# Ten small tables of a recommendation tower: landing the raw tables under their lower parts, and looking five of them up in fp32 in the first round

## The edit

The three staging areas are gone. A raw tile over all ten tables is laid over the lower parts: `table_raw` is given up before `table_lo` is made, so both have the same place, and the difference is written over the raw table. No table load waits for another. Tables 0, 1, 3, 5 and 7 (by their number among the ten) are looked up in round 0 straight from the raw fp32 table, eight fp32 matmuls each, and are split at the end of round 0. The two gathers that waited for staging areas wait no longer; the placing of the dense features moves from after table 1 to the end of round 0, and the order of the first loads changes. Rounds 1 to 7 are as before.

```diff
-STAGINGS = 3
+RAW_AT_FIRST = (0, 1, 3, 5, 7)
...
+        with nc.sbuf_tensor("table_raw", [TP, X, M, D], fp32) as table_raw:
+            pass
         table_lo = sb("table_lo", [TP, X, M, D], fp32r)
...
+        split_order = [x for x in range(X) if x not in RAW_AT_FIRST] + list(RAW_AT_FIRST)
+        raw = [table_raw[:, x] for x in range(X)]
...
             def load_table(x):
-                a = area_of(x)
-                if x >= STAGINGS:
-                    sp.wait_ge(table_lo_ready, x - STAGINGS + 1)
...
-                    sp.dma_start(staging[a][part], source[part]).then_inc(table_landed[a], DMA)
+                    sp.dma_start(raw[x][part], source[part]).then_inc(table_landed[x], DMA)
...
             sp.dma_start(ids_sb[:, 0:1], ids_p[:, 0:1]).then_inc(ids_landed[0], DMA)
+            load_ids_wide(0)
             load_table(0)
-            load_ids_wide(0)
             load_table(1)
+            load_ids_wide(1)
             load_table(2)
-            sp.dma_start(ids_sb[:, 1:], ids_p[:, 1:]).then_inc(ids_landed[1], DMA)
...
+            load_table(5)
+            sp.dma_start(ids_sb[:, 1:], ids_p[:, 1:]).then_inc(ids_landed[1], DMA)
+            load_table(6)
             load_ids_wide(3)
...
+            load_table(9)
+            load_dense(0)
             load_ids_wide(5)
...
-                elif c == 8:
-                    pool.wait_ge(table_lo_ready, 8)
-                elif c == 10:
-                    pool.wait_ge(table_lo_ready, 9)
...
# ScalarE
-            prepare_table(0)
-            prepare_table(1)
+            prepare_table(2)
             for i in range(PAIRS):
                 for x in range(X):
-                    if i == 0 and x + 2 < X:
-                        prepare_table(x + 2)
+                    if i == 0 and x in (1, 3, 5, 7):
+                        prepare_table(split_order[x // 2 + 1])
                     place(i, x)
...
+                if i == 0:
+                    place_dense(i)
+                    prepare_table(0)
+                    prepare_table(1)
                 turn(i, 5)
+                if i == 0:
+                    prepare_table(3)
...
                 turn(i, 6)
...
+                if i == 0:
+                    prepare_table(5)
                 turn(i, 7)
+                if i == 0:
+                    prepare_table(7)
...
# VectorE
             def prepare_table(x):
-                dve.wait_ge(table_hi_ready, x + 1)
+                dve.wait_ge(table_hi_ready, split_order.index(x) + 1)
+                if x in RAW_AT_FIRST:
+                    dve.wait_ge(looked_up, x + 1)
...
             for x in range(X):
-                prepare_table(x)
+                if x not in RAW_AT_FIRST:
+                    prepare_table(x)
                 build_onehot(0, x)
...
+                if i == 0:
+                    prepare_table(0)
+                    prepare_table(1)
                 if i + 1 < PAIRS:
                     build_onehot(i + 1, 0)
                     build_onehot(i + 1, 1)
                 move_gram(i, 0)
                 if i == 0:
+                    prepare_table(3)
...
                 move_gram(i, 2)
+                if i == 0:
+                    prepare_table(5)
+                    prepare_table(7)
                 move_gram(i, 3)
...
# TensorE
+                    if i == 0 and x in RAW_AT_FIRST:
+                        pe.wait_ge(table_landed[x], 2 * DMA)
+                    elif i == 0 or (i == 1 and x in RAW_AT_FIRST):
+                        pe.wait_ge(table_lo_ready, split_order.index(x) + 1)
...
                 for m in range(*part_of):
+                    if i == 0 and x in RAW_AT_FIRST:
+                        last = nc.tensor.matmul(look_ps[x % 2][:], raw[x][:, m, :], onehot[:, x % ONEHOTS, m, :].bitcast(fp32),
+                                                start=(m == 0), stop=(m == M - 1))
+                        continue
```

More of the change, by code:

```diff
@@ L117, in dlrm_tower @@
         ids_wide_landed = [sem(f"ids_wide_landed{r}") for r in range(IDS_BUFFERS)]
-        table_landed = [sem(f"table_landed{a}") for a in range(STAGINGS)]
+        table_landed = [sem(f"table_landed{x}") for x in range(X)]
         table_hi_ready = sem("table_hi_ready")
@@ L184, in load_table @@
             def load_table(x):
-                a = area_of(x)
-                if x >= STAGINGS:
-                    sp.wait_ge(table_lo_ready, x - STAGINGS + 1)
-                source = table[ON_CHIP[x]].rearrange("(p m) d -> p (m d)", m=M)
+                source = table[ON_CHIP[x]].rearrange("(p m) d -> p m d", m=M)
                 for part in (slice(0, split_at), slice(split_at, TP)):
-                    sp.dma_start(staging[a][part], source[part]).then_inc(table_landed[a], DMA)
+                    sp.dma_start(raw[x][part], source[part]).then_inc(table_landed[x], DMA)
             def load_ids_wide(w):
@@ L225, in _ @@
             sp.dma_start(ids_sb[:, 0:1], ids_p[:, 0:1]).then_inc(ids_landed[0], DMA)
+            load_ids_wide(0)
             load_table(0)
-            load_ids_wide(0)
             load_table(1)
+            load_ids_wide(1)
             load_table(2)
-            sp.dma_start(ids_sb[:, 1:], ids_p[:, 1:]).then_inc(ids_landed[1], DMA)
-            load_ids_wide(1)
             load_table(3)
@@ L234, in _ @@
             load_table(4)
+            load_table(5)
+            sp.dma_start(ids_sb[:, 1:], ids_p[:, 1:]).then_inc(ids_landed[1], DMA)
+            load_table(6)
             load_ids_wide(3)
[L236 to L239, removed]
             load_table(7)
             load_table(8)
+            load_ids_wide(4)
+            load_table(9)
+            load_dense(0)
             load_ids_wide(5)
-            load_table(9)
             for k in (KT, KT - 1, 0, 1, 2):
@@ L295, in _ @@
             nc.gpsimd.iota(row_id[:], pattern=[[1, M]], base=0, channel_multiplier=M).then_inc(row_id_ready, 1)
+            nc.gpsimd.memset(ident[:], 0.0).then_inc(ident_zeroed, 1)
+            pool.wait_ge(ident_zeroed, 1)
+            nc.gpsimd.affine_select(out=ident[:], in_=ident[:], compare_op=ALU.not_equal, fill=1.0, base=0,
+                                    pattern=[[-1, P]], channel_multiplier=1).then_inc(ident_ready, 1)
             pool.wait_ge(ids_landed[0], DMA)
@@ L298, in _ @@
                 gather(c)
[L299 to L303, removed]
             pool.wait_ge(ids_landed[1], DMA)
@@ L313, in prepare_table @@
             def prepare_table(x):
-                act.wait_ge(table_landed[area_of(x)], (x // STAGINGS + 1) * 2 * DMA)
-                copy(table_hi[:, x].rearrange("p m d -> p (m d)"), staging[area_of(x)]).then_inc(table_hi_ready, 1)
+                act.wait_ge(table_landed[x], 2 * DMA)
+                copy(table_hi[:, x], raw[x]).then_inc(table_hi_ready, 1)
             def place(i, x):
@@ L370, in _ @@
                             relu2(i - 2, 0)
-                        place_dense(i)
+                        if i:
+                            place_dense(i)
                     elif x == 3:
@@ L414, in prepare_table @@
             def prepare_table(x):
-                dve.wait_ge(table_hi_ready, x + 1)
-                nc.vector.tensor_tensor(table_lo[:, x].rearrange("p m d -> p (m d)"), staging[area_of(x)],
-                                        table_hi[:, x].rearrange("p m d -> p (m d)").bitcast(fp32),
-                                        ALU.subtract).then_inc(table_lo_ready, 1)
+                dve.wait_ge(table_hi_ready, split_order.index(x) + 1)
+                if x in RAW_AT_FIRST:
+                    dve.wait_ge(looked_up, x + 1)
+                nc.vector.tensor_tensor(table_lo[:, x], raw[x], table_hi[:, x].bitcast(fp32), ALU.subtract).then_inc(table_lo_ready, 1)
             def build_onehot(i, x):
@@ L524, in look_up @@
                 if part_of[0] == 0:
-                    if i == 0:
-                        pe.wait_ge(table_lo_ready, x + 1)
+                    if i == 0 and x in RAW_AT_FIRST:
+                        pe.wait_ge(table_landed[x], 2 * DMA)
+                    elif i == 0 or (i == 1 and x in RAW_AT_FIRST):
+                        pe.wait_ge(table_lo_ready, split_order.index(x) + 1)
                     pe.wait_ge(onehot_ready, n + 1)
```

## The computation

```python
e = jnp.stack([tbl_0[ids[:, 0]], ..., tbl_25[ids[:, 25]]], axis=1)     # (2048, 26, 128) fp32
sd = jnp.einsum('bfd,bd->bf', e, dense)
ss = jnp.einsum('bfd,bgd->bfg', e, e)
z = jnp.concatenate([dense, sd, ss[:, iu, ju]], axis=1)                # iu, ju: upper triangle, k=1
h = jnp.maximum(jnp.concatenate([z, dense], axis=1) @ W_top1 + b_top1, 0.0)
h = jnp.maximum(h @ W_top2 + b_top2, 0.0)
return h @ W_top3
```

## Where the time went without the edit

| | before |
|---|---|
| median of three runs | 376.12 us (374.26 to 381.46) |
| the profiled execution | 376.4 us, span 374.6 us |
| TensorE matmul busy | 337.2 us, 90% |
| VectorE busy | 228.6 us, 61% |
| ScalarE busy | 167.2 us, 45% |
| GpSimd busy | 250.5 us, 67% |
| DMA | 46.33 MB, 124 GB/s over the span |
| TensorE matmul busy, 0 to 60 us | 38.7 us |
| last gather issued | 329.68 us |
| last transpose starts | 343.7 us |

### One profiled run, no edit

How to read it: one execution, slowest core, us unless ns; L and a number is a source line. 1 busy time by engine, 2 the same in 40 slices (tenths; PEclk the granted TensorE clock), 3 DMA queues, 4 the chain that set the end, 5 groups by cost and what they waited for, 6 DMA issues and landing times.

```text
span 374.6 us, 13505 instructions
## 1 busy us (share of the span) xinstructions
PE 337.2 (90%) x6176; PEld 308.4 (82%) x6176; DVE 228.6 (61%) x162; ACT 167.2 (45%) x228; POOL 250.5 (67%) x263
## 2 busy tenths in 40 slices
PE   0768787799989999999999999999999999998696
PEld 0658666789878999989889988898898988897684
DVE  2869954996357916795367915894377816871121
ACT  2355662365334742465254642375154633565021
POOL 6878877777777777777777777777777777720000
PEclk9996999999999999999999999999999999999899
DMA  6998942757256443655257443745276534700210
GB/s 162 256 247 201 308 115 77 194 119 123 65 159 139 117 92 91 182 115 118 62 155 150 114 88 117 164 107 119 53 172 133 118 79 143 130 26 3 98 40 0
DMA packets 37540, 46.33 MB, mean 124 GB/s; under 512 B 18570, under 2 KB 30474, under 8 KB 37484
## 3 DMA queue, kind: packets, MB, share of 16 engines
q1 hardware_dynamic: 23156, 27.29, 30.2%
q0 software_dynamic: 8192, 16.79, 17.8%
q10 hardware_dynamic: 6136, 1.39, 1.8%
HBM read 38.36 MB, written 7.09 MB: 121 GB/s over the span
## 4 chain that ended last, share of the span: by engine, by line
PE 77%; DVE 9%; issue 4%; DMA 4%; ACT 3%; ACTq 1%; SPq 1%; DVEq 0%
PE look_ps L532 35%; PE gram_ps L559 12%; PE mlp_ps L578 12%; DVE onehot L427 7%; PE turn_ps L543 7%; PE mlp_ps L586 6%; ACT vecs L311 2%; DMA dots<-in_dense_t 2%; DMA rows<-in_tbl 2%; PE mlp_ps L593 1%; ACTq L342 1%; PE look_ps L663 1%; PE look_ps L696 1%; DVE w_lo L463 1%; PE mlp_ps L673 1%
## 5 line engine op out<-in xcount | busy, mean ns | idle before, releaser
L290 POOL DMA_INDIRECT rows<-in_tbl,ids_sb x256 | 249.4, 974 | 79.3 <-issue 76.3
L427 DVE TENSOR_TENSOR onehot<-ids_wide,row_ps 125x2048 fp32r<-125x2048 int32 x80 | 180.3, 2282 | 36.2 <-PE look_ps L532 35.5
L532 PE MATMUL look_ps<-onehot,table_hi 125*128 125x256 f32 x640 | 170.2, 302 | 23.5 <-DVE onehot L427 18.2
L532 PE MATMUL look_ps<-onehot,table_lo 125*128 125x256 f32 x640 | 161.6, 289 | 0.3 <-issue 0.3
L532 PEld LDWEIGHTS look_ps<-onehot,table_hi 125*128 125x128 f32 x640 | 126.1, 197 | 31.5 <-issue 24.6
L532 PEld LDWEIGHTS look_ps<-onehot,table_lo 125*128 125x128 f32 x640 | 126.5, 198 | 0.3
L311 ACT ACTIVATE vecs<-look_ps 128x256 f32<-128x256 f32 x80 | 53.5, 695 | 118.1 <-PE look_ps L532 58.2
L311 ACT ACTIVATE vecs<-turn_ps 128x512 f32<-128x512 f32 x64 | 80.4, 1256 | 37.0 <-PE turn_ps L543 37.0
L437 DVE COPY products<-gram_ps 128x432 f32<-128x432 f32 x32 | 19.4, 606 | 81.3 <-PE gram_ps L559 79.7
L559 PE MATMUL gram_ps<-vecs 128*27 128x27 f32 x4096 | 53.6, 192 | 8.1 <-issue 7.0
L559 PEld LDWEIGHTS gram_ps<-vecs 128*27 128x27 f32 x4096 | 44.0, 104 | 20.0 <-issue 11.0
(11 more groups left out here) (54 smaller groups left out, 116.8 us busy)
## 6 DMA issues: line engine op xcount, KB each, us to landing
ids_wide<-in_ids_t SPq DMA_DIRECT2D x40, 256.0 KB
bounce<-products SPq DMA_DIRECT2D x8, 864.0 KB, 4.1
rows<-in_tbl,ids_sb POOLq DMA_INDIRECT x256
rows<-in_tbl SPq DMA_DIRECT2D x6, 448.0 KB
products<-in_tbl SPq DMA_DIRECT2D x4, 448.0 KB
dots<-bounce SPq DMA_DIRECT2D x48, 26.0 KB
dots<-bounce ACTq DMA_DIRECT2D x48, 26.0 KB
dots<-in_dense_t SPq DMA_DIRECT2D x8, 128.0 KB
```

The costliest lines, as they stand in the source:

```text
L290: nc.gpsimd.indirect_dma_start(out=rows[:, buffer, at, :], out_offset=None, in_=table[f], in_offset=bass.IndirectOffsetOnAxis(ap=ids_sb[:, ...
L427: nc.vector.tensor_tensor(onehot[:, x % ONEHOTS], ids_wide[0:TP, w % IDS_BUFFERS, x % IDS_BATCH, :].unsqueeze(1).to_broadcast([TP, M, NS]) ...
L532: last = nc.tensor.matmul(look_ps[x % 2][:], part[:, x, m, :], onehot[:, x % ONEHOTS, m, :], start=(m == 0 and part is table_hi), stop=(m ...
```

## Forecast, written ahead of the run

Round 0 was taken as bound by VectorE, a table every 3.35 us, with the DMA bound close behind. 376.1 - 6 (round 0) + 2.5 (given back) = about 372.5 us, range 367.5 to 377.

## Measured

About level: a run takes 0.48% more time than it did.

| | before | after |
|---|---|---|
| median (20 executions each) | 377.92 us | 378.54 us |
| lowest, highest | 372.75, 383.24 us | 376.65, 381.09 us |
| profiled execution, its span | 376.4, 374.6 us | 379.79, 378.0 us |
| first transpose of round 0 starts (right behind the fourth lookup) | 24.97 us | 27.61 us |
| fifth transpose of round 0 starts (right behind the last lookup) | 47.76 us | 46.21 us |

The ratio is 1.0048, with a 95% interval of 1.0025 to 1.0071: the changed kernel is slower by 1.8 us (0.9 to 2.7). This ratio is of the executions in the chip's faster state alone; the medians of all twenty lie only 0.6 us apart. The fixed points in the table, each from one profiled execution, split the difference.

What follows compares the result with a forecast made beforehand.

Steps and rivals of the forecast that it cites:

- the gain of round 0: Round 0, to its last lookup: ends at about 42 us, where it ended at 47.9; 6 us gained.
- it mostly fits beside VectorE's 5.8 us for a pair of tables: Round 0's raw lookups: an fp32 lookup takes TensorE about 3.7 us against 1.9, mostly hidden beside VectorE's work.
- the five splits counted as time won: VectorE in round 0: five splits taken off its path, 5 x 1.2 = 6.1 us.
- The earlier start of 3 us: Start of round 0: the first matrix, begun at 8.87 us before, need not await a split; about 3 us earlier.
- TensorE's half pace: Opposite case, TensorE's first ten microseconds and after a pause: 7 us per raw lookup, late copies on top; about 381 us.
- The bound by the DMA queues: Loads of round 0: tables, ids and gathers at 249 GB/s put the last table at about 37 us, the end at 42.
- What is given back, 2.5 us: After round 0's last lookup: four copies of 1.06 us and dense placement of 0.73, partly hidden by pauses; about 2.5 us.
- VectorE's late splits fall into its waits for the dot products: Behind round 0: VectorE's five late splits fit into its waits for the dot products; no separate cost given.

## Looking back

### Why the prediction was wrong

**The forecast was 372.5 us, 6 us gained in round 0 and 2.5 given back; measured were 378.54 us, against 377.92 us before.** Instead of a gain there is a loss, of 0.5% by the ratio and 0.2% by the medians. The larger miss is the gain of round 0: 1.55 us in the profiled execution of the changed kernel, 2.8 to 3.1 us in four variants of it that look up the same five tables raw.

**The main cause of the outcome.** Of the 5.6 us of VectorE's work taken out of round 0, 3.8 us came back as waits of VectorE, 8.5 us of idle time instead of 4.7, and the work put behind round 0 cost 3.1 us, twice the 1.55 us of gain that were left. Of the idle time 4.8 us went by until the third table had landed and been copied, 1.8 us for two tables behind it, and 2.0 us for fp32 lookups that held a 0/1 buffer. With the late splits left out the kernel measured 0.9945 of the time before; with all ten tables split ahead and only the loads and the dense features as in the change, 1.0001 (0.9965 to 1.0038); as it is, 1.0048.

**The step that failed: "it mostly fits beside VectorE's 5.8 us for a pair of tables", and with it the five splits counted as time won.** The prediction took a dearer fp32 lookup of 3.7 us to run beside VectorE's work, so that a pair of tables would cost 5.8 us instead of 6.7. The price was right: 16 instructions took 3.69 us. But the two are not side by side. All raw tables but the first have odd numbers and so use the same one of the two 0/1 buffers; building a matrix there (2.29 us) must wait until the fp32 lookup before it is through. The two take turns, and a pair takes at least 6.12 us. With these lookups cut to half their matmuls, in a kernel that also leaves out the loads of two tables, VectorE's waits for them were gone, 1.5 us, and a pair took 5.53 us. These turns are the smaller part of the miss, as the next step shows.

**The earlier start of 3 us.** The first lookup began 1.5 us earlier, and nothing came of it. At the first transpose, behind four tables of which three were raw, the changed kernel stood 2.6 us behind the one before (27.61 against 24.97 us; 2.1 to 2.5 us in the variants), where the forecast had it well ahead. Three things show in the rows. The third table was copied at 15.56 us, 1.7 us later than before, with a block of ids now loaded ahead of it, and VectorE waited 4.8 us. The fourth lookup waited 1.7 us for ScalarE, which stood at the landing of table 4. And that lookup took 3.7 us instead of 2.1. TensorE's half pace up to 14.2 us made the first two lookups longer, and both kernels were through with them at about 19.3 us. But it did not bind: with half the matmuls they ended 3.7 us sooner, and the third lookup started only 0.6 us sooner. No run loads the third table earlier, so what an early landing would bring is not shown; the buffer of its matrix was free only when the first lookup ended, at 15.7 us.

**The bound by the DMA queues, "about 37 us" for the last table and 42 us for the end.** The last table was copied at 39.6 us, and the 5 us behind it were 6.8 (copy 1.06, difference 1.2, matrix 2.3, lookup 2.15, with gaps). The late loads did not bind: with 1 MB less of them the round ended at 44.83 us, no earlier than the 44.65 to 44.93 us with all of them. The early ones did, those of tables 2 and 4. One later load did so in the changed kernel's profiled execution: table 6 landed late, a pair took 7.35 us instead of 6.12, and the round ended at 46.21 us.

**What was right in part.** Of the gain of round 0, 1.7 us came with the new loads and the later place of the dense features, with no raw lookup at all (46.05 against 47.76 us). The raw lookups brought about 1.2 us more, and none in the execution where a table landed late.

**What is given back, 2.5 us.** The size was near, 3.1 us, and it fell where forecast, between the fifth transpose and round 1 (23.19 to 26.28 us). One of its reasons was wrong. It was said that VectorE's late splits fall into its waits for the dot products. The two first ones stand before the first matrices of round 1, wait for ScalarE's late copies, and push the first copy of dot products from 51.6 to 56.2 us; TensorE waits 0.9 us for it. With all late splits left out the stretch fell by 1.6 us and the kernel became 0.55% faster than the one before (0.9945, 0.9895 to 0.9995). The other 1.3 to 1.5 us are there in the kernels that place the dense features late but split nothing late (24.5 to 24.7 us against 23.2). They look like the price of that placing, since the first dot products start 2.5 us behind the fifth transpose instead of 0.9. Moving the placing alone shortened the stretch by only 0.1 us, because the late copies then hold up TensorE instead. That this is the price of the placing is therefore argued and not shown.

**What stays open.** With the usual 44.8 us for round 0 and a stretch of about 26.4 us, round 1 would start about 0.3 us later than before. The medians of all twenty executions lie 0.6 us apart, the ratio says 1.8 us (0.9 to 2.7). Whether there is a rest to explain, and whether TensorE's stops for nothing shown, up to 2.0 us long, are it, no experiment settled.

### What to carry to other kernels

When work is taken off the busiest engine, ask what it will wait for next: here up to two thirds of the time won came back as waits. List them in order of time, from the start. The first was a load: an earlier start is worth nothing when the third table still lands at 15.6 us. Look at what stands ahead of each load in its queue, and at what an engine must do in program order before it frees a buffer; ScalarE stood at a table's landing while a finished lookup waited to be moved.

When an operation is made dearer on an engine that has idle time, look for the buffer that it holds: with two buffers, a producer and a consumer of unequal lengths overlap only as long as the dear ones don't all fall on the same buffer. The sum to form is producer plus consumer for one buffer, not the busy time of each engine. Before work is put off, list what stands behind it in program order at its new place: in VectorE's 5.4 us idle before two late splits it had built the next matrices.

### What the runs showed of the hardware

- An fp32 matmul of 256 columns is two instructions of 379 ns, 3.69 us for eight of them one behind the other; sixteen fp32r matmuls of the same shape took 2.15 us. Once TensorE ran at full pace the raw lookup thus cost 1.7 times the split one.
- The first ten fp32 matmul instructions started 0.43 us apart and the later ones 0.215, while the row of the granted clock said 1.00 for both; durations have to be looked at as well. Later the row did show it: in the kernel before, TensorE waited 3.5 us up to 29.12 us, the granted clock read 0.55 from 30 to 35 us, and fp32r matmuls started 0.21 us apart instead of 0.12. VectorE set the pace there, so it cost nothing.
- TensorE stopped inside runs of matmuls, for 0.2 to 2.0 us, with no wait that the profile shows. In two kernels that differ in the place of one VectorE instruction the stop was at one place in the one (1.38 us in the last dot products) and at another in the other (1.82 us in a lookup).
- One 500 KB table landed late enough in one execution to make a pair of tables take 7.35 us instead of 6.12: it was copied at 29.66 us, and at 27.98 to 28.33 us in the three variants that load all tables and look the same five up raw.
